# One Relu of the last stage goes ahead of the router's Exp in ScalarE's order

## The diff under test

In ScalarE's order for a step, the Relu of expert 2's first layer is issued before the Exp of the router's top differences, both for the same group; before, it came right behind it. Nothing else differs.

```diff
                         rb(2, g[1])
                         rhr(g[0])
                         rb(4, g[1])
+                        ra(2, g[0])
                         etop_(g[0])
-                        ra(2, g[0])
                         rb(3, g[1])
                         ep_(g[0])
```

## The computation

```python
rh = relu(features @ router_w1 + router_b1)
expert_logits = softmax(rh @ router_w2 + router_b2)
top_w, top_i = top_k(expert_logits, 2)
routing_weights = softmax(top_w)
h1 = relu(features @ expert_w1[e] + expert_b1[e])     # e = 0..5, all six for every row
h2 = relu(h1 @ expert_w2[e] + expert_b2[e])
expert_out = h2 @ expert_w3[e] + expert_b3[e]
combined = sum over the two chosen experts of routing_weight * expert_out
x = x + combined
```

## The kernel as it stood

| | |
|---|---|
| median of 3 runs | 893.0 us (887.49 to 894.31) |
| span of the profiled execution | 887.6 us |
| TensorE busy | 842.4 us (95%) |
| VectorE busy | 727.1 us (82%) |
| ScalarE busy | 552.6 us (62%) |
| GpSimd busy | 433.4 us (49%) |
| 640 to 680 us, in the last stage: TensorE, VectorE, ScalarE busy | 38.91, 34.83, 21.98 of 40 us |

### Profiler output for the unedited kernel

One profiled execution on the slowest core, in us unless ns is written; L12 is line 12 of the kernel. 1 busy time (PEld: TensorE's weight loads), 2 busy tenths in 40 slices (PEclk: granted clock), 3 DMA queues, 4 the chain that ended last, 5 costly groups with the idle time before them and its releaser, 6 DMA issues.

```text
span 887.6 us, 23631 instructions
## 1 busy us (share of the span) xinstructions
PE 842.4 (95%) x6722; PEld 676.5 (76%) x6723; DVE 727.1 (82%) x2864; ACT 552.6 (62%) x1167; POOL 433.4 (49%) x428
## 2 busy tenths in 40 slices
PE   8999999999866999999999998899999999999998
PEld 8788888888755999999999997555555555555553
DVE  5899999999846897777777877888888888888863
ACT  4799999889734566666666653455555555555564
POOL 3348888887767143320100022865556666666300
PEclk9999999999967999999999999999999999999999
DMA  4612121213114776666666651333334443433322
GB/s 122 186 31 74 56 70 56 71 54 108 44 33 146 208 207 164 181 176 171 170 173 162 182 143 37 113 117 118 114 114 127 130 141 131 131 119 113 101 84 95
DMA packets 102414, 105.95 MB, mean 119 GB/s; under 512 B 27102, under 2 KB 86384, under 8 KB 100176
## 3 DMA queue, kind: packets, MB, share of 16 engines
q1 hardware_dynamic: 91808, 86.36, 33.4%
q0 software_dynamic: 8880, 18.19, 6.6%
q10 hardware_dynamic: 1664, 0.66, 0.3%
HBM read 79.94 MB, written 25.23 MB: 118 GB/s over the span
## 4 chain that ended last, share of the span: by engine, by line
PE 33%; issue 16%; POOL 13%; DVE 4%; ACT 1%; DMA 1%; SPq 1%; ACTq 0%; POOLq 0%; DVEq 0%
PE banks L2220 15%; PE banks L2257 10%; POOL expert_rows L1542 9%; PE banks L2381 2%; PE banks L2232 2%; POOL rs_c L1560 2%; PE banks L2349 1%; PE banks L2373 1%; POOL xb_c L1552 1%; DMA slots_out<-ys 1%; PE banks L2289 1%; PE banks L2278 1%; DVE base_all L1916 1%; ACT h L1626 0%; DVE st_d L1924 0%
## 5 line engine op out<-in xcount | busy, mean ns | idle before, releaser
L1542 POOL DMA_INDIRECT expert_rows<-slots_out,slot_c x128 | 145.7, 1138 | 89.8 <-DVE ys L1777 58.5
L371 POOL DMA_INDIRECT slots_in<-flat,slot_now x120 | 120.2, 1002 | 35.2 <-issue 34.9
L2220 PE MATMUL banks<-xT_hi,w_hi 128*128 128x256 f32 (+1 forms) x426 | 125.7, 295 | 0.6 <-DVE w_lo L1794 0.6
L2220 PE MATMUL banks<-xT_hi,w_lo 128*128 128x256 f32 (+1 forms) x426 | 119.7, 281 | 0.0
L2220 PE MATMUL banks<-xT_lo,w_hi 128*128 128x256 f32 (+1 forms) x426 | 119.4, 280 | 0.0
L2257 PE MATMUL banks<-w_sb,prod 128*128 (+1 forms) x852 | 106.7, 274 | 2.4 <-DVE ys L1777 2.4
L2257 PEld LDWEIGHTS banks<-w_sb,prod 128*128 128x128 f32 (+1 forms) x852 | 101.0, 191 | 2.9 <-issue 2.7
L2220 PEld LDWEIGHTS banks<-xT_hi,w_hi 128*128 128x128 f32 (+1 forms) x426 | 75.1, 176 | 1.1 <-issue 1.1
L2220 PEld LDWEIGHTS banks<-xT_lo,w_hi 128*128 128x128 f32 (+1 forms) x426 | 75.4, 177 | 0.0
L2220 PEld LDWEIGHTS banks<-xT_hi,w_lo 128*128 128x128 f32 (+1 forms) x426 | 75.2, 176 | 0.0
L1600 ACT ACTIVATE w_hi<-w_raw 128x684 fp32r<-128x684 f32 x71 | 54.9, 773 | 29.6 <-PE banks L2220 25.3
(11 more groups left out here) (312 smaller groups left out, 2407.7 us busy)
## 6 DMA issues: line engine op xcount, KB each, us to landing
gate_bc<-gates_dram SPq DMA_DIRECT2D x16, 1536.0 KB
w_raw<-in_w SPq DMA_DIRECT2D x71, 342.0 KB, 3.4
xs<-slots_in SPq DMA_DIRECT2D x71, 128.0 KB, 2.7
slots_out<-ys SPq DMA_DIRECT2D x71, 128.0 KB, 3.1
base_all<-in_x SPq DMA_DIRECT2D x16, 256.0 KB, 3.2
out<-ob SPq DMA_DIRECT2D x16, 256.0 KB, 2.8
slots_in<-zrow SPq DMA_DIRECT2D x20, 128.0 KB
adjt<-in_adj_t SPq DMA_DIRECT2D x32, 64.0 KB
```

The source lines that it names most:

```text
L371: G.indirect_dma_start(out=slots_in, out_offset=bass.IndirectOffsetOnAxis(ap=slot_now0[p][:, n:n + 1], axis=0), in_=flat[p][:, n // 2, :], ...
L1542: G.indirect_dma_start(out=rows[p][:, n, :], out_offset=None, in_=slots_out[0:filled(g) * R, :], in_offset=bass.IndirectOffsetOnAxis(ap=sl ...
L2220: last = T.matmul(banks[bank][0:m, half * R:(half + 1) * R], ww[:, par, n * HIDP + c * P:n * HIDP + c * P + m], xx[:, par, :], start=q == ...
```

## Forecast, written ahead of the run

TensorE was taken to pace the last stage, waiting for expert 2's Relu; 0.5 us a group times 13 to 15 groups gave 6.5 to 7.5 us off 893.0, so 886 us expected, within 881 to 893.

## Timing with the edit

The edit saved 0.83% of the run time.

The changed kernel takes 883.28 us (881.36 to 886.70, 7 runs) against 892.71 us (887.42 to 894.31, 7 runs) of the kernel before. The ratio is 0.9917, with a 95% interval of 0.9889 to 0.9945: some 7.4 us less, between 4.9 and 9.9. The medians lie 9.4 us apart, since the seven runs before fall into two groups, three at 887.42 to 889.53 and four at 892.71 to 894.31, and their median is the lowest of the upper group.

What follows compares the result with a forecast made beforehand.

Steps and rivals of the forecast that it cites:

- the Relu end just before the Exp could start: ScalarE, step at 758 us: expert 2's Relu, moved ahead, runs to about 760.3, just before the Exp would start anyway.
- The feared way to a slower time: Last stage: expert 5's product ends late, Relu delays Exp, VectorE's router chain 0.5 us later in 16 groups; some 897 us.
- part would not come back: Adjacency product behind expert 0 needs VectorE's normalized rows, finished at 761.20, weights load at 761.75: room about 0.5 us a group.
- 0.5 us a group: Last stage, TensorE: reckoned gain per group, times 13 to 15 groups, 6.5 to 7.5 us off 893.0.
- The second bound: VectorE's wait for TensorE before the residual sum, 4.8 us, about 0.4 us a group, takes up most before VectorE limits.

## Looking back

### Why the prediction was right

**The main cause.** The last stage is paced by TensorE, and in 14 of 15 steps expert 0's first product had to wait until ScalarE had emptied the bank with expert 2's Relu. That Relu stood behind an Exp that waited up to 2.9 us for VectorE. These pauses were 10.2 us over 15 steps; with the Relu ahead of the Exp they were 0.3 us. Of the 9.9 us, 3.5 us turned into a new pause of the adjacency product, which waits for VectorE's normalized rows. The rest, 6.4 us, is close to the 6.28 us that the stage lost in the traces (296.57 to 290.29 us). The kernel went from 892.71 to 883.28 us; its ratio of 0.9917 stands for 7.4 us, between 4.9 and 9.9. The forecast was 6.5 to 7.5 us.

**That the pause is on the path** was shown from three sides. With ScalarE's order left as it was, and the Exp made earlier by taking VectorE's differences ahead of a gating product, the kernel gained as much (0.9922). With the Relu put one place later the pauses grew by 7.1 us and the kernel took 1.0085 times as long. With another Relu moved ahead of the Exp and expert 2's left behind it, the pauses and the time stayed (10.2 us, 1.0001).

**That nothing had to be paid.** The forecast had the Relu end just before the Exp could start. It did, by 0.24 us in the step at 759 us and 0.71 us in the step at 779 us, so the Exp still waited for VectorE. The feared way to a slower time, an Exp held back by the Relu, showed in three of the 16 steps, the first two and the last: there the Exp started 0.78, 0.91 and 1.2 us behind the start of the differences, and in the others 0.2 to 0.3 us. It cost TensorE nothing: the adjacency product did not pause in the two of them that have one behind (0.0 us).

**That part would not come back.** The forecast put the gain at 0.5 us a group, less than the pause, since the normalized rows were finished only about 0.5 us ahead of the adjacency product. The mean step, from one group to the next, fell from 20.69 to 20.15 us, by 0.54 us. The size of the pause was read too low: the profile's list of waits showed 7.8 us in 13 waits, and the distances between the starts of the passes 10.2 us, because the modelled end of a pass (0.40 us behind its start) lies beyond the point at which the next could start (0.23 us). It did not matter much, but luck helped. The rows were the limit in eight of the 15 steps: there the pause had been 0.76 to 1.13 us, the adjacency product then paused for 0.30 to 0.52 us, and 4.0 of 7.5 us were gained, 0.5 us a step. In the other seven the pause had been 0.54 us or less, and 2.4 of its 2.7 us were gained with no new pause; the step at 758 us, from which the forecast read its 0.5 us, is one of these. So two different limits gave nearly the same amount. That the rows' lateness was the bound in the eight was tested: with the rows taken ahead of the gating product on top of the change, the adjacency product's pause went from 3.5 to 0.2 us and the step to 20.01 us.

**The second bound** that was named, VectorE's idle time ahead of the sum that takes in the graph product, was used up as forecast: 4.8 us before, 0.0 after, from 600 to 840 us. VectorE as a whole did not limit yet, since with the rows taken first the mean step fell further, from 20.15 to 20.01 us.

### What to carry to other kernels

Where an engine works in a fixed order, look for an instruction whose own inputs are long there, that stands behind one that waits, and that the pacing engine waits for. Moving it ahead cost nothing here, where it mostly ended before the other's input came. Size the gain not by the pause alone but by the next wait of the pacing engine, that is by how long before its use the next input is finished. Filling idle time of an engine that does not pace, with work that nobody waits for, was worth nothing (1.0001).

### What the runs showed of the hardware that was not expected

GpSimd's addition (L1552, 1.28 us) held back some of the VectorE instructions that it met until it had ended. In the changed kernel the gating product took 2.27 us from 777.23 in place of 0.68 us, and ended 0.57 us behind the addition (777.65 plus 1.28); with the order changed, the differences took 1.64 us in place of 0.18 us, and the gating product was back at 0.68 us:

```profile
777.23 2.27 DVE L1968 TENSOR_TENSOR prod<-act,gate_bc 128x512 f32<-128x512 f32 x1
777.65 1.28 POOL L1552 TENSOR_TENSOR xb_c<-x,gb 128x512 f32<-128x512 f32 x1
```

Of these two, the one that stands there at the moment pays. The gating product's 1.3 to 1.6 us more are part of why the differences, and with them the Exp, came so late in the kernel before. Not every instruction pays. In one step of the kernel before, the addition of the logits' bias, which reads one of its inputs from PSUM, and the maxima, which read one tensor, ran inside GpSimd's addition in their usual times (0.26 and 0.29 us, against 0.24 and 0.29 us in the step at 778 us); the gating product behind them was stretched to 1.01 us. In another step a small copy took 1.25 us, against a median of 0.17 us:

```profile
572.52 1.31 POOL L1552 TENSOR_TENSOR xb_c<-x,gb 128x512 f32<-128x512 f32 x1
572.79 0.26 DVE L1974 TENSOR_TENSOR lg_c<-banks,rb 128x16 f32<-128x16 f32 x2 [1.30 <-PE banks L2316]
...
573.17 0.29 DVE L1983 MAX8 top_c<-lg_c 128x8 f32<-128x8 f32 x3
...
573.37 1.01 DVE L1968 TENSOR_TENSOR prod<-act,gate_bc 128x512 f32<-128x512 f32 x1
...
840.49 1.28 POOL L1552 TENSOR_TENSOR xb_c<-x,gb 128x512 f32<-128x512 f32 x1
840.55 1.25 DVE L1898 COPY deg<-deg_all 128x4 f32<-128x4 f32 x1 [0.30 <-POOL rs_c L1560]
```

The Trainium skill, page "SBUF — State Buffer", section "Who interferes with whom", says that a VectorE instruction with two SBUF inputs contends with a GpSimd instruction that reads SBUF, and calls the ports that they share an exclusive lock. The rows of the gating product agree: it ended 0.57 us behind the addition. The same section says that issue order decides who blocks; by the recorded starts VectorE was first by 0.42 us and still waited, but GpSimd's spans are rough, so the order isn't settled by this trace. That moving GpSimd's addition away would give the time back was not tried.
